# TensorE's semaphore updates in a fused graph and attention layer: eight a tile in place of fifteen

## The diff under test

Groups count one semaphore, `released`; it starts at the number of one-hot slots (6), and the gathers wait for a count that is higher by 6 - 4. The second update of each group goes, with its one-column matmul. The last group's update is `agg_made` itself. The two turns share one update, `turned`, after the second. The last product and the transposes of the tile before share one, `lin_done`, after the transposes.

```diff
-                    pool.wait_ge(s["released"], b // U + 1)
+                    pool.wait_ge(s["released"], b // U + 1 + OG - RG)
...
-                    add(0, stop=True).then_inc(s["oh_used"], 1)
+                    add(0, stop=True).then_inc(s["agg_made"], 1)
                     return
                 if part is None:
                     for k in range(U):
                         r = add(k)
-                    d = mm(ps_deg[:, 0:1], zero16[:], ones16[:, 0:1], start=True, stop=True, skip_group_check=True)
...
-                    r, d = (mm(ps_deg[:, 0:1], zero16[:], ones16[:, 0:1], start=True, stop=True,
-                               skip_group_check=True) for _ in range(2))
+                    r = mm(ps_deg[:, 0:1], zero16[:], ones16[:, 0:1], start=True, stop=True, skip_group_check=True)
                 r.then_inc(s["released"], 1)
-                d.then_inc(s["oh_used"], 1)
...
                 group(fb // U, t, "last", fb % U)
-                mm(ps_deg[:, 0:1], zero16[:], ones16[:, 0:1], start=True, stop=True, skip_group_check=True
-                   ).then_inc(s["agg_made"], 1)
...
-            pe.sem_inc(s["released"], RG)
-            pe.sem_inc(s["oh_used"], OG)
+            pe.sem_inc(s["released"], OG)
...
-                        r = nc.tensor.transpose(ps_ta[:, c * P:(c + 1) * P], ah[:, (k - 1) % SLOTS, c * P:(c + 1) * P], ident[:])
-                    r.then_inc(s["turned_ah"], 1)
+                        nc.tensor.transpose(ps_ta[:, c * P:(c + 1) * P], ah[:, (k - 1) % SLOTS, c * P:(c + 1) * P], ident[:])
...
                         r = nc.tensor.transpose(ps_tp[:, c * P:(c + 1) * P], w32[:, c * P:(c + 1) * P], ident[:])
-                    r.then_inc(s["turned_p"], 1)
+                    r.then_inc(s["turned"], 1)
...
-                    three(ps_b[:, :], lambda c: pT[:, 0, c, :], lambda c: pT[:, 1, c, :],
-                          lambda c: wm[:, 0, c, :], lambda c: wm[:, 1, c, :], C).then_inc(s["lin_made"], 1)
+                    r = three(ps_b[:, :], lambda c: pT[:, 0, c, :], lambda c: pT[:, 1, c, :],
+                          lambda c: wm[:, 0, c, :], lambda c: wm[:, 1, c, :], C)
...
                         r = nc.tensor.transpose(ps_tx[:, c * P:(c + 1) * P], xn2[:, c * P:(c + 1) * P], ident[:])
-                    r.then_inc(s["turned_x2"], 1)
+                if real(i - 1) or real(i - 2):
+                    r.then_inc(s["lin_done"], 1)
...
-                    dve.wait_ge(s["oh_used"], q + t + 1)
+                    dve.wait_ge(s["released"], q + 1)
...
-                    after(dve, s["lin_made"], t + 1)
+                    after(dve, s["lin_done"], t + 1)
```

More of the change, by code:

```diff
@@ L272, in program @@
             ksum_made ksb_made gt_copied vt_made vtm_made m_made mhi_made matrix_split
-            arrived released iota_made oh_made oh_used q_made w_made den_made den2_made rec_made p_made turned_ah turned_p
-            turned_x2 agg_made dg_made rd_made ah_made ahT_hi ahT_lo pT_hi pT_lo lin_made xa_made x2_made x2_stored
+            arrived released iota_made oh_made q_made w_made den_made den2_made rec_made p_made turned
+            agg_made dg_made rd_made ah_made ahT_hi ahT_lo pT_hi pT_lo lin_done xa_made x2_made x2_stored
             st2_made mv2_made std2_made rs2_made xn2_made sraw_made sc_made negm_made exp_made
@@ L521, in _ @@
                         it = a * ROUNDS + g
-                        pool.wait_ge(s["released"], (it + 1) * RG)
+                        pool.wait_ge(s["released"], (it + 1) * RG + OG - RG)
                         pool.sem_inc(s["turn"], 1)
@@ L910, in keep_ah @@
                 act.wait_ge(s["rd_made"], t + 1)
-                after(act, s["turned_ah"], t - SLOTS + 1)
+                after(act, s["turned"], t - SLOTS + 1)
                 F(ah[:, k % SLOTS, :], ps_agg[:, :], ACT.Copy, scale=rd[:]).then_inc(s["ah_made"], 1)
@@ L993, in layer @@
                 if real(t):
-                    after(act, s["turned_x2"], t + 1)
+                    after(act, s["lin_done"], t + 2)
                     F(tile(t)[:, 0:C, :], ps_tx[:, :].rearrange("p (c n) -> p c n", c=C), ACT.Copy).then_inc(s["x2T_hi"], 1)
@@ L1002, in layer @@
                 if real(t):
-                    after(act, s["turned_ah"], t + 1)
+                    after(act, s["turned"], t + 1)
                     F(ahT[:, 0], ps_ta[:, :].rearrange("p (c n) -> p c n", c=C), ACT.Copy).then_inc(s["ahT_hi"], 1)
-                    after(act, s["turned_p"], t + 1)
+                    after(act, s["turned"], t + 1)
                     F(pT[:, 0], ps_tp[:, :].rearrange("p (c n) -> p c n", c=C), ACT.Copy, scale=SP_).then_inc(s["pT_hi"], 1)
@@ L1295, in weigh @@
                 after(dve, s["q_made"], t + 1)
-                after(dve, s["turned_p"], t)
+                after(dve, s["turned"], t)
                 V.scalar_tensor_tensor(out=w32, in0=ps_q[:, :], scalar=0.0, in1=ksb[:], op0=ALU.max,
@@ L1362, in layer @@
                     after(dve, s["rs2_made"], t + 1)
-                    after(dve, s["turned_x2"], t)
                     V.tensor_scalar(xn2, x2, mv[:, 0:1], rstd, ALU.subtract, ALU.mult).then_inc(s["xn2_made"], 1)
@@ L1410, in _ @@
             layers(dve, layer)
-            dve.wait_ge(s["oh_used"], 1)
             dve.wait_ge(s["pooled_made"], 1)
```

## The computation

```python
xn = layernorm(x)
agg = segment_sum(xn[src], dst); ah = agg / deg
gnn = xn @ W1.T + b1 + ah @ W2.T + b2
q, k = relu(xn @ Wq.T), relu(xn @ Wk.T)          # linear attention, 16 heads of 32
p = q @ (k.T @ v) / (q @ sum(k) + eps)
x = x + gnn + (p @ proj_w.T + proj_b)
x = x + ffn(layernorm(x))                         # pooled softmax gate, top 2 of 8 experts
```

## Baseline

| | us |
|---|---|
| time, median of 3 | 1938.49 |
| lowest and highest | 1915.16, 1946.80 |
| the profiled execution | 1925.27 |
| its span | 1923.5 |
| TensorE busy in the span | 1657.1 (86%) |
| GpSimd busy | 846.4 (44%) |
| VectorE busy | 1062.5 (55%) |
| mean granted TensorE clock | 0.914 |

### One profiled run, no edit

The page is one execution under the profiler, slowest core; times in us unless marked ns, Lnnn a source line. Parts: engine busy times, 40 slices in busy tenths (PEclk is TensorE's granted clock), DMA queues, the critical chain, the costliest instruction groups (busy, mean ns, idle before and its releaser), DMA issues.

```text
span 1923.5 us, 29256 instructions
## 1 busy us (share of the span) xinstructions
PE 1657.1 (86%) x7546; PEld 766.3 (40%) x7547; DVE 1062.5 (55%) x2216; ACT 608.0 (32%) x997; POOL 846.4 (44%) x873
## 2 busy tenths in 40 slices
PE   5998999688887887888878888888888887999997
PEld 2444344333333433334433333433334433444443
DVE  8676222455454554555545454554555555676677
ACT  6677221022122221222222222222222223455554
POOL 2454500655556555656555655556656551000000
PEclk8999999888898988999888898888999888899999
DMA  9867622555556655666556655666666562322332
GB/s 274 221 179 174 150 53 61 164 170 172 167 177 198 183 160 166 188 183 187 161 170 191 182 180 152 183 187 189 190 188 185 176 181 85 105 88 87 115 103 98
DMA packets 165342, 308.82 MB, mean 161 GB/s; under 512 B 70378, under 2 KB 72964, under 8 KB 165036
## 3 DMA queue, kind: packets, MB, share of 16 engines
q0 software_dynamic: 62720, 205.57, 36.5%
q1 hardware_dynamic: 34912, 59.68, 9.5%
q10 hardware_dynamic: 67660, 42.96, 8.7%
HBM read 255.80 MB, written 39.49 MB: 154 GB/s over the span
## 4 chain that ended last, share of the span: by engine, by line
PE 39%; issue 17%; another core or an unknown queue 12%; DVE 11%; ACT 4%; DMA 4%; DVEq 2%; ACTq 1%; SPq 0%; POOL 0%; POOLq 0%
PE bank L543 9%; PE bank L538 9%; PE bank L539 9%; DMA work<-in_x 4%; PE bank L607 4%; PE bank L608 3%; DVE work L1342 1%; DVE work L1339 1%; DVE st L1345 1%; PE bank L696 1%; ACT L1010 1%; PE bank L698 1%; PE bank L697 1%; PE bank L790 1%
## 5 line engine op out<-in xcount | busy, mean ns | idle before, releaser
L511 POOL DMA_INDIRECT ring<-table,src_col x784 | 756.2, 965 | 631.7 <-PE bank L633 320.9
L607 PE MATMUL bank<-ring,onehot 128*128 x830 | 317.6, 383 | 21.1 <-issue 12.8
L608 PE MATMUL bank<-ring,onehot 128*128 x830 | 317.1, 382 | 0.0
L538 PE MATMUL bank<-wts,xT 128*128 128x512 f16 x588 | 256.0, 435 | 34.1 <-issue 18.5
L539 PE MATMUL bank<-wts,xT 128*128 128x512 f16 x588 | 253.9, 432 | 9.5 <-issue 9.3
L1195 DVE TENSOR_SCALAR dg<-bank 128x1 f32<-128x1 f32 x49 | 7.7, 158 | 407.5 <-remote 375.2
L912 ACT ACTIVATE work<-bank,rd 128x512 f32<-128x512 f32 x49 | 33.7, 687 | 574.6 <-DVE rd L1198 322.8
L539 PE MATMUL bank<-wts,work 128*128 128x512 f16 x392 | 153.7, 392 | 46.2 <-issue 45.8
L1187 DVE TENSOR_TENSOR onehot<-iota_t,dst_col 128x512 f32 x244 | 168.9, 692 | 41.7 <-DVE iota_t L1181 29.5
L538 PE MATMUL bank<-wts,work 128*128 128x512 f16 x392 | 151.8, 387 | 36.2 <-issue 35.9
L543 PE MATMUL bank<-wts,work 128*128 128x512 f16 x392 | 129.3, 440 | 51.4 <-issue 50.6
(11 more groups left out here) (277 smaller groups left out, 2693.4 us busy)
## 6 DMA issues: line engine op xcount, KB each, us to landing
ring<-table,src_col POOLq DMA_INDIRECT x784
x_rows<-work ACTq DMA_DIRECT2D x49, 256.0 KB
work<-in_x ACTq DMA_DIRECT2D x48, 256.0 KB
ring<-x_rows SPq DMA_DIRECT2D x12, 1024.0 KB, 5.3
out_x<-ring SPq DMA_DIRECT2D x12, 1024.0 KB
table<-xT SPq DMA_DIRECT2D x46, 256.0 KB, 2.2
ring<-in_x SPq DMA_DIRECT2D x42, 256.0 KB, 2.8
xT<-in_L_mix_qkv_weight SPq DMA_DIRECT2D x2, 1024.0 KB, 9.8
```

Of the source, the lines that this page charges most:

```text
L511: pool.indirect_dma_start(ring[:, n, :], None, table[:, :], bass.IndirectOffsetOnAxis(ap=ap, axis=0)).then_inc(slot_loaded[n], 16)
L538: mm(out_, wh(c), mh(c), start=first and c == 0, stop=False)
L607: mm(ps_agg[:, :], w[:, k, :], rows[:, k, 0:D], start=start, stop=False, skip_group_check=True)
L608: r = mm(ps_agg[:, :], w[:, k, :], rows[:, k, D:2 * D], start=False, stop=stop, skip_group_check=True)
```

## Timing with the edit

Change in run time: -0.85%.

| | before | after |
|---|---|---|
| median of 26 runs, us | 1930.65 | 1936.16 |
| lowest and highest, us | 1915.16, 1947.45 | 1901.31, 1962.27 |
| the profiled execution, us | 1925.27 | 1925.45 |
| its span, us | 1923.5 | 1923.5 |
| mean granted clock | 0.914 | 0.918 |

The ratio of the changed kernel to the one before is 0.9915, with a 95% interval of 0.9879 to 0.995: within 2%, where 1765 us were forecast. The ratio leaves out every run more than 1.5% above the fastest of its kernel, which keeps 24 of the 26 runs before and, as the changed kernel's are spread more widely, 8 of its 26. Over all 26 its median is 0.3% higher, so a gain of 0.85% is not shown, and neither is a loss. The loop's step is unchanged: 26.3 us a tile before, (1575.0 - 413.9) / 44 = 26.4 us after.

A forecast was written before the change was run, and what follows sets the result against it. TensorE was taken to bound the tile loop, held by a queue of unseen signals at 26.3 us a tile; a gain of 3.5 us over 49 tiles, 172 us, gave 1765 us, with a range of 1680 to 1890.

The forecast's parts named there:

- the matmuls of 0.58 us: TensorE in the tile loop: after the stall its matmuls were said to take 0.58 us and not 0.38.
- The step that failed: TensorE in the tile loop: signals drain too slowly at fifteen a tile, and the engine is held once too many are pending.
- this wait: VectorE's wait for the tile's last signalling matmul: no visible releaser in 42 tiles of 46, 356.5 us in all.
- The sum: Tile loop: 3.5 us a tile counted as gain, 49 x 3.5 = 172 us, as part of TensorE's idle time is real waits.
- The first half: Tile loop without stalls: a tile could lose 4.1 us idle and some 1.5 us slow clock, coming to about 21 us.
- The slow clock: TensorE in the tile loop, at a clock of 0.89: some 1.5 us a tile that could go without stalls.
- The second half: GpSimd then stands in the way: 16 gathers a tile at 0.94 us plus 0.3 us of issue are 20 us.
- The small terms: TensorE's five one-column matmuls a tile, 0.1 us or so each, and merged waits said to have no late reader.
- The waits for the merged updates: Turned aggregate's copy and result's sum each wait for four transposes more, without late reader; a slower ending was about 1950 us.
- The rival: Tile loop: stalls not from signals, only small matmuls go, 1910 us; likelier among the rivals, no separate chance; within 2% had 0.17.

## Afterwards

### Why the prediction was wrong

**The time did not move because the number of TensorE's updates was never what held it.** The forecast was 1765 us for a loop with eight updates a tile in place of fifteen; the changed kernel took 1936.16 us against 1930.65 us, ratio 0.9915 (0.9879 to 0.995). With 25 updates a tile and the same matmuls the kernel took 1924.03 us and had the same stalls, 212 us in the loop against 198 us. What holds TensorE are GpSimd's long runs of close gathers, which the change leaves as they are: with two small writes behind each gather the stalls fell from 198 us to none.

**What the prediction saw was there.** It said that TensorE's updates were seen some 7 us late once a tile, and that TensorE meanwhile stood still before matmuls that wait for nothing. Both are in the traces, before and after: the update of a tile's last group is seen 6.7 us late in the median tile of both. One reading of its rows was off: the matmuls of 0.58 us that it put after the stall, at 967.23 and 969.33 us, lie inside it; those after it take 0.63 us.

**The step that failed** is the cause that it gave for this wait: "I read this as TensorE's signals draining too slowly at fifteen a tile, with the engine held once too many are pending." A queue that fills with updates was inferred from two rows, the late update and the stall. Neither row says what fills it. In both traces the stall ends 2.1 us after the last of a run of gathers on GpSimd (each an indirect DMA of 128 rows) that follow each other by 1.25 us, and begins 12 to 13.5 us after the first. When two small writes on GpSimd spread the gathers to 1.52 us and more, there was no stall in the loop and every update was seen at once, with eight updates a tile. With 1.35 us most of the stall time stayed (145 us). Halving the bytes of each gather changed nothing (220 us of stalls, 1947.22 us), so it is the gathers' pitch and the length of their runs, and not the bytes. Whether it is GpSimd's instructions or the rows and landings of their DMAs, and by which path they hold TensorE, is not shown.

The Trainium skill has the cost of an update in "TensorE: Matmul & The Clock Gate", section "The cost: per-tile semaphore tail": increments serialize, by a fit at 26.3 ns each. An estimate from that page is 7 x 26.3 ns x 49 = 9 us for this change, if each increment stood in TensorE's way, and 22 us for seventeen more a tile. The kernel with seventeen more took 1924.03 us where the kernel before took 1934.61 us beside it, so here no such cost shows.

**The sum**, 49 tiles x 3.5 us = 172 us, rested on a loop of about 21 us a tile without stalls, with GpSimd's 20 us of gathers just below. None of the 3.5 us came: the step was 26.3 us before and 26.4 us after. The first half holds: with a quarter of the gathers left out and the rest spaced, the loop ran at 20.4 us a tile, at the full clock, and the kernel took 1634.3 us. The slow clock was put at 1.5 us a tile and is worth 3: TensorE was busy for 22.2 us a tile before (252.88 of 300 us, step 26.3) and for 19.2 us there (281.83 of 300 us, step 20.4). The second half is the trap. Sixteen gathers fit into 20 us only at 1.25 us each, and in runs of twelve or more at that pitch TensorE stalls; spaced until the stalls were gone they took nearly 27 us a tile, and the kernel took 1936.16 us, as long as before. What the spacing gave back in stalls it took in GpSimd's time. What all sixteen gathers would take in shorter runs, with a pause between them, was not tried: with a quarter of the gathers left out and none spaced, 41 runs of nine at 1.25 us had no stall of more than one step.

**The small terms.** The one-column matmuls were put at 0.1 us each; in the trace before, the next matmul starts 0.03 us after them. Where nothing held TensorE (those fewer and spaced gathers, in both kernels), the whole change was worth 12.6 us (1634.3 us against 1646.92 us). With those matmuls put back alone, the kernel took 1945.39 us where the kernel before took 1934.61 us beside it, a ratio of medians of 1.0056 where the changed kernel's is 1.0029; what they are worth by themselves, and what the updates are, stays open. The waits for the merged updates, said to have no late reader, were not tried alone; in none of the three pairs of kernels with and without the change is the changed one slower beyond its spread.

**The rival** that stalls come from something other than updates, at 1910 us, was named and given too little. It was right that the stalls stay; of the gain that it took from the small matmuls the medians show none. As an example it had instructions that come late; from 540 to 1600 us only five blocks were fetched for 41 tiles.

### What to carry to other kernels

When an engine's signals are seen late and it stalls on nothing, line up the stall's start and end with every other engine's activity over many tiles before counting what the engine itself does; here a few tiles would have shown that each stall ends with a run of gathers. Adding updates is the cheaper test than removing them: seventeen more, with no effect, settle in one run what a rewrite of the waits could not. And a wait that goes away when another engine is slowed is only worth what that engine can spare.

### What the runs showed that was not expected

- A run of gathers that GpSimd issues each 1.25 us comes to hold TensorE: after some 12 us its updates are seen late (6.7 us in the median tile) and it issues one instruction each 0.70 us, or a multiple, until 2 us after the last gather. The length of the run decides: of runs of twelve or more (15 us and longer) 47 of 48 had it before the change and 46 of 47 after, and of 41 runs of nine (11 us), in the kernel with a quarter of the gathers left out, none had a stall of more than one step.
- 44% of the instructions that TensorE issued in this slow way started within 0.05 us after a DMA's completion was recorded; of moments taken at random 11% do, inside the stalls 10%.
- The clock falls with the stall: the mean granted clock from 800 to 1100 us was 0.90 in the changed kernel and 1.00, 2.4 GHz throughout, with fewer and spaced gathers. Matmuls late in a stall and after it take 0.58 to 0.63 us in place of 0.38 us; from 979 to 984 us of the changed kernel the granted clock was 0.50, 1.2 GHz. Waiting for rows costs clock too: with all gathers spaced, and no stall, it was 0.94.
- A releaser given as "remote" on one core can be the engine next door whose update is late: the same wait names TensorE once the gathers are spaced.
